# Graph layer rewritten in strips of 512 rows, with row sums of the adjacency taken from natural rows on ScalarE

## What was changed

The graph layer now goes in eight strips of 512 rows. A strip's degrees are taken from natural rows on ScalarE, with no halving on GpSimd: all 4096 columns for strip 0, all but the first 512 for strip 1, all but the first 1024 for the other six (51 loads of 1 MB where 40 were). What is left comes from the transposed blocks with j < 2, summed on VectorE and turned into columns by TensorE. A strip's y and z use x of that strip alone, so x is prepared strip by strip. Inverse roots are worked out on VectorE (an integer guess and three Newton steps) with no ScalarE square root. y stays in `acc`, and the eviction of a strip's first sum adds the diagonal's own term. Loops over blocks are unrolled into one script; the products of the last seven groups finish row strips one at a time, and ELU, layernorm and logits of a finished strip run beside the next strips' products. GpSimd only issues transfers there. The last group's end is cut into two pairs of tiles. Eight expert weights instead of six are loaded at the end of the layer. The ring stays at four slots.

```diff
-NPAIR = NB // 2
-PT = 2 * SUB
 RING = 4
-EARLY = 6
+EARLY = 2 * RING
+NATURAL = [0, 1, 2, 2, 2, 2, 2, 2]
...
+def pieces_of(t):
+    at, width = NATURAL[t] * BW, N - NATURAL[t] * BW
+    tiles = [t * SUB + r for r in range(SUB)]
+    out = []
+    while width >= SLOT // 2 + BW:
+        big = min(SLOT, width)
+        out += [Piece(t, [(n, at, big)]) for n in tiles]
+        at, width = at + big, width - big
+    if width:
+        together = max(1, SLOT // width)
+        out += [Piece(t, [(n, at, width) for n in tiles[k:k + together]]) for k in range(0, SUB, together)]
...
+        fill = {1: (0, [1]), 2: (1, [2])}
+        order = [(0, 0)]
+        for t in range(1, NB):
+            head[t] = [(t, t - 1)]
+            if t - 1 in fill:
+                i, js = fill[t - 1]
+                head[t] += [(i, j) for j in js]
+            if t >= 2:
+                head[t].append((t, t - 2))
+            tail[t] = [(t + 1, j) for j in range(t - 1)] if t + 1 < NB else [(0, j) for j in range(2, NB - 1)]
+            order += head[t] + tail[t] + [(t, t)]
+        ends = [(0, [7]), (6, [7]), (5, [6, 7]), (4, [5, 6, 7]), (3, [4, 5, 6, 7]), (1, [3, 4, 5, 6, 7]),
+                (2, [3, 4, 5, 6, 7])]
...
+            each = -(-len(pieces) // len(front)) if pieces else 0
+            for b in front:
+                multiply(b)
+                for piece in pieces[:each]:
+                    out.append(("piece", piece))
...
+            for k in tail[t]:
+                multiply(blocks[k])
+            multiply(d)
...
+        def sum_rows(p):
+            act.wait_ge(raw_loaded[p.slot], 16 * p.load)
+            line = raw[:, p.slot, :, :].rearrange("p a i -> p (a i)")
+            for k, (tile, at, width) in enumerate(p.runs):
+                run = line[:, k * width:(k + 1) * width]
+                far = int(at > NATURAL[p.t] * BW)
+                act.activation(run, run, ACT.Copy, accum_out=sum_a[:, tile, far:far + 1]).then_inc(summed_a, 1)
...
+        def evict(g):
+            dve.wait_ge(block_done, g.blocks[-1].n + 1)
+            if g.n:
+                dve.wait_ge(acc_added, g.n)
+            if g.whole:
+                for k in range(SUB):
+                    n = g.i * SUB + k
+                    last = dve.scalar_tensor_tensor(acc[:, n, :], acc[:, n, :], dinv[:, n:n + 1],
+                                                    ps_prod[:, g.buf, k, :], ALU.mult, ALU.add)
+                last.then_inc(acc_added, 1)
...
+        def product(b):
+            pe.wait_ge(a_low, b.n + 1)
+            if b.first and b.group.before:
+                pe.wait_ge(acc_added, b.group.before.n + 1)
...
+            for sub in range(SUB):
+                if b.diagonal:
+                    pe.wait_ge(z_low, b.i * SUB + sub + 1)
+                for i in range(SUB):
+                    last = partial(b, sub, i)
+            last.then_inc(block_done, 1)
```

More of the change, by code:

```diff
@@ L40 @@
 WIDTHS = dict(ident=P, before=P, lane=P, tile=SLOTS, expert=E, step=NT, column=CW, row=1)
[L43 to L77, removed]
 def const_slices():
@@ L97, in step, with __init__ @@
         self.eng.wait_ge(self.sem, self.n)
+class Piece:
+    def __init__(self, t, runs):
+        self.t, self.runs = t, runs
+        self.width = runs[0][2]
 class Block:
[L103 to L110, removed]
@@ L113, in blocks_of, with __init__ @@
[L113 to L127, removed]
-    return out
+    def __init__(self, i, j):
+        self.i, self.j = i, j
+        self.diagonal = i == j
+        self.sums = j < NATURAL[i]
+        self.first = self.closes = False
@@ new lines, with __init__, scripted, multiply @@
+class Plan:
+    def __init__(self):
+        blocks = {(i, j): Block(i, j) for i in range(NB) for j in range(NB)}
+        self.pieces = [pieces_of(t) for t in range(NB)]
+        fill = {1: (0, [1]), 2: (1, [2])}
+        order = [(0, 0)]
+        runs = {t: [(t, j) for j in range(t + 1)] for t in range(NB)}
+        groups = [Group(t, [blocks[k] for k in runs[t]], True, t == NB - 1) for t in range(NB)]
+        head, tail = {}, {}
+        for t in range(1, NB):
[3 more added lines that the diff above has]
+                head[t] += [(i, j) for j in js]
+                groups.append(Group(i, [blocks[i, j] for j in js], False, False))
+            if t >= 2:
[4 more added lines that the diff above has]
+                (2, [3, 4, 5, 6, 7])]
+        for i, js in ends:
+            order += [(i, j) for j in js]
+            groups.append(Group(i, [blocks[i, j] for j in ((2, 3, 4, 5, 6, 7) if i == 0 else js)], False, True))
+        self.mult = [blocks[k] for k in order]
+        assert len(set(order)) == NB * NB
+        for n, b in enumerate(self.mult):
+            b.n = n
+        for g in groups:
+            g.blocks.sort(key=lambda b: b.n)
+        self.groups = sorted(groups, key=lambda g: g.blocks[-1].n)
+        taken = {}
+        for n, g in enumerate(self.groups):
+            g.n = n
+            g.blocks[0].first, g.blocks[-1].closes = True, True
+        for g in sorted(groups, key=lambda g: g.blocks[0].n):
+            free = [k for k in range(2) if k not in taken or taken[k].blocks[-1].n < g.blocks[0].n]
+            free.sort(key=lambda k: taken[k].n if k in taken else -1)
+            g.buf = free[0]
+            g.before = taken.get(g.buf)
+            taken[g.buf] = g
+            for b in g.blocks:
+                b.group = g
+        self.ending = [g for g in self.groups if g.ends]
+        self.units = [Unit(u, g.i * SUB, SUB) for u, g in enumerate(self.ending[:-1])]
+        tile = self.ending[-1].i * SUB
+        self.units += [Unit(len(self.units) + q, tile + q * YT, YT) for q in range(SUB // YT)]
+        self.script = self.scripted(blocks, head, tail)
+        self.numbered()
+    def scripted(self, blocks, head, tail):
+        end = self.mult[-1].n
+        before, after = {}, {}
+        for g in self.groups:
+            if g is not self.ending[-1]:
+                before.setdefault(min(g.blocks[-1].n + 2, end + 1), []).append(("evict", g))
+        e = d = 0
+        for unit, g in zip(self.units, self.ending[:-1]):
+            e = max(g.blocks[-1].n + 2, e + 2)
+            d = max(e + 1, d + 2)
+            for kind, n in (("exp", e), ("relu", e + 1), ("x2", d), ("norm", d + 1), ("turn", d + 2),
+                            ("turned", d + 4), ("logit", d + 4)):
+                after.setdefault(min(n, end), []).append((kind, unit))
+        out = []
+        def multiply(b):
+            out.extend(before.get(b.n, []))
+            if b.diagonal and not b.sums:
+                out.append(("load", b))
+            if b.diagonal and b.i < 3:
+                out.extend([("split", b), ("z", b.i), ("product", b)])
+            elif b.diagonal:
+                out.extend([("z", b.i), ("split", b), ("product", b)])
+            else:
+                out.extend([("load", b), ("split", b), ("product", b)])
+            out.extend(after.get(b.n, []))
+        for t in range(NB):
+            d = blocks[t, t]
+            if t == 0:
+                p = self.pieces[0]
+                out += [("x", 0), ("first", 0)] + [("load", d)] * d.sums + [("prep", 0)]
+                for k, piece in enumerate(p):
+                    out.append(("piece", piece))
+                    if k in (2, 5):
+                        out.append(("x", 1 + k // 3))
+                    if k in (4, 7):
+                        out.append(("prep", 1 + k // 6))
+                multiply(d)
+                continue
+            early = {1: (3, 4), 2: (5, 6, 7)}.get(t, ())
+            if t < 3 and d.sums:
+                out.append(("load", d))
+            pieces, front = list(self.pieces[t]), [blocks[k] for k in head[t]]
+            each = -(-len(pieces) // len(front)) if pieces else 0
+            for b in front:
+                multiply(b)
+                for piece in pieces[:each]:
+                    out.append(("piece", piece))
+                    if early:
+                        out.append(("x", early[0]))
+                        out.append(("prep", early[0]))
+                        early = early[1:]
+                del pieces[:each]
+            if t >= 3 and d.sums:
+                out.append(("load", d))
+            for k in tail[t]:
+                multiply(blocks[k])
+            multiply(d)
+        for b in self.mult[self.mult.index(blocks[NB - 1, NB - 1]) + 1:]:
+            multiply(b)
+        out.extend(before.get(end + 1, []))
+        return out
+    def numbered(self):
+        n_run = n_sum = 0
+        self.sums_by = [0] * NB
+        free_at = {}
+        for at, (kind, what) in enumerate(self.script):
+            if kind == "piece":
+                free_at[what] = at
+                n_run += len(what.runs)
+                what.n_run = n_run
+            if kind == "load" and what.sums:
+                n_sum += 1
+                what.n_sum, what.older_sum = n_sum, self.sums_by[what.i]
```

(257 more changed lines are left out.)

579 lines of the change are left out of this document (99 added, 480 removed).

## The program it belongs to

```python
def _L0_gnn_ref(x, adj, w):
    A = adj + jnp.eye(adj.shape[0], dtype=adj.dtype)
    deg = jnp.sum(A, axis=1)
    d_inv_sqrt = jax.lax.rsqrt(deg)
    A_hat = A * d_inv_sqrt[:, None] * d_inv_sqrt[None, :]
    return jax.nn.elu((A_hat @ x) @ w)
# x is (4096, 256), adj (4096, 4096), w (256, 256), all float32
x = x + _L0_gnn_ref(_layernorm(x, axis=-1), adj, L0_gnn_w)
x = x + _L0_ffn_ref(_layernorm(x, axis=-1)[None], ...)[0]   # 8 experts, top 2
```

## Baseline

| what | value |
|---|---|
| median time of the runs | 935.28 us |
| profiled execution: span (this execution's own time) | 929.2 us |
| TensorE busy | 726.0 us (78%) |
| VectorE busy | 640.7 us (69%) |
| ScalarE busy | 367.9 us (40%) |
| GpSimd busy | 370.4 us (40%) |
| high part of a block, ScalarE L398 | 64 of 1,913 ns |
| low part of a block, VectorE L586 | 64 of 2,429 ns |
| natural-row loads / transposed-block loads | 40 / 64, 1 MB each |

### One profiled run, no edit

The page is one execution under the profiler, slowest core; times in us unless marked ns, Lnnn a source line. Parts: engine busy times, 40 slices in busy tenths (PEclk is TensorE's granted clock), DMA queues, the critical chain, the costliest instruction groups (busy, mean ns, idle before and its releaser), DMA issues. The chain is left out here.

```text
span 929.2 us, 15648 instructions
## 1 busy us (share of the span) xinstructions
PE 726.0 (78%) x5340; PEld 678.7 (73%) x5341; DVE 640.7 (69%) x931; ACT 367.9 (40%) x559; POOL 370.4 (40%) x260
## 2 busy tenths in 40 slices
PE   2664997998999999998999141269999999999900
PEld 2554997998999999998898141248878888888700
DVE  5997757589754899857676859945555555555546
ACT  2569676562454333443543522312222222222223
POOL 2471230037000455027764824535555555555400
PEclk9997997999999999998999555579999999999955
DMA  9679897785467554465552343222222222222169
GB/s 334 233 272 355 326 391 286 272 337 206 166 228 274 195 195 166 159 226 182 182 194 78 114 148 106 108 86 69 73 66 73 69 72 69 68 69 71 58 214 340
DMA packets 58048, 165.59 MB, mean 178 GB/s; under 512 B 5968, under 2 KB 31824, under 8 KB 49552
## 3 DMA queue, kind: packets, MB, share of 16 engines
q1 hardware_dynamic: 45872, 138.98, 41.3%
q0 software_dynamic: 7776, 21.77, 7.5%
q10 hardware_dynamic: 4352, 4.20, 1.3%
HBM read 147.23 MB, written 17.69 MB: 177 GB/s over the span
## 5 line engine op out<-in xcount | busy, mean ns | idle before, releaser
L802 PE MATMUL ps_prod<-w1r,w2l 128*128 128x256 f32 (+1 forms) x2048 | 378.9, 287 | 33.4 <-DVE w1l L616 19.3
L802 PEld LDWEIGHTS ps_prod<-w1r,w2l 128*128 128x128 f32 x2048 | 325.6, 195 | 35.7 <-issue 17.3
L802 PE MATMUL ps_prod<-w1l,w2l 128*128 128x256 f32 (+1 forms) x1024 | 292.6, 286 | 0.0
L586 DVE TENSOR_TENSOR w2l<-raw,w2l 128x2048 fp32r<-128x2048 f32 x64 | 155.3, 2429 | 80.4 <-ACT w2l L398 79.5
L802 PEld LDWEIGHTS ps_prod<-w1l,w2l 128*128 128x128 f32 x1024 | 199.7, 195 | 0.0
L398 ACT ACTIVATE w2l<-raw 128x2048 fp32r<-128x2048 f32 x64 | 122.4, 1913 | 167.0 <-PE ps_prod L802 167.0
L1249 POOL DMA_INDIRECT parts<-yo,dst x71 | 70.1, 987 | 116.2 <-DVE yo L1306 115.8
L1276 ACT ACTIVATE hr<-ps_ht 128x512 fp32r<-128x512 f32 x71 | 42.4, 597 | 117.6 <-PE ps_ht L1363 117.6
L1355 PE MATMUL ps_o<-w2r,hr 128*128 x284 | 85.5, 301 | 4.1 <-issue 2.5
L1241 POOL DMA_INDIRECT xg<-rows,ids x71 | 69.0, 972 | 33.3 <-PE ps_xt L1343 15.8
L1355 PE MATMUL ps_o<-w2l,hr 128*128 x284 | 80.3, 283 | 0.0
(11 more groups left out here) (151 smaller groups left out, 1243.9 us busy)
## 6 DMA issues: line engine op xcount, KB each, us to landing
raw<-adj_in SPq DMA_DIRECT2D x64, 1024.0 KB, 4.9
raw<-adj_rows_in SPq DMA_DIRECT2D x40, 1024.0 KB, 6.8
y<-parts SPq DMA_DIRECT2D x32, 256.0 KB, 8.8
b1a<-w_in SPq DMA_DIRECT2D x10, 512.0 KB, 3.5
acc<-x_in SPq DMA_DIRECT2D x4, 1024.0 KB, 11.5
rows<-sum_v SPq DMA_DIRECT2D x16, 256.0 KB, 2.4
out<-acc ACTq DMA_DIRECT2D x16, 256.0 KB, 5.8
z<-x_in POOLq DMA_DIRECT2D x12, 256.0 KB, 3.2
```

The source lines that it names most:

```text
L586: dve.tensor_tensor(al[:, k, :, :], raw[:, b.slot, :, :], ar[:, k, :, :].bitcast(F32), ALU.subtract).then_inc(a_low, 1)
L802: last = pe.matmul(ps_prod[:, strip, i, :], lhs, rhs, start=(half == 0 and i % 2 == 0 and sub == 0 and q == 0), stop=(half == 1 and sub == ...
```

## Timing with the edit

New time over old: 1.108, so slower.

The changed kernel takes 1,035.8 us (median of 4 runs, 1,032.3 to 1,040.8) against 934.7 us of the kernel before, measured again on the same chip: a ratio of 1.108 (95% interval 1.104 to 1.112), 101 us slower. 876 us were predicted.

What follows compares the result with a forecast made beforehand. The graph layer was taken as a transfer-bound fill, TensorE-bound products and a tail: products end near 43 + 364 + 67 = 474 us, 32 us earlier, the tail saves 25 us, together 57 us, about 878 us. Forecast 876 us, range 845 to 905.

Steps and rivals of the forecast that it cites:

- Start of the products: Beginning of the graph layer: first products start near 43 us, where they started near 86 us.
- the fill: Graph layer's first part, bound by transfers: 11.5 MB at 339 GB/s, 34 us, then some 9 us before products start.
- The floor: Graph layer's products: 169 matmuls take 20 us where nothing stops them, so 3,072 take 364 us.
- the allowance of 67 us: Among the products: added to 364 us for strip stalls, logits and column sums, so products end near 474 us.
- 15 us together with the logits: Among the products: column sums and logits counted at 15 us in all.
- The 16 us at strip 1: Among the products: stall at strip 1, whose two products need 9 loads, 27 us against 11 us of TensorE.
- some 6 us for each later strip: Among the products: stall at each of six later strips, from bunched pieces that four slots cannot hold ahead.
- Tail: From the last eviction to the logits: 16 us instead of 41 us.
- the gain of 25 us: Tail of the graph layer: 25 us saved with one strip left, cut in pairs, and no GpSimd pass.
- The sum itself: Shift of the logits, the rest of the kernel unchanged: 57 us earlier, about 878 us.
- The strongest way: Head blocks of strips 2 to 7: loads, sums and splits through four slots stall TensorE, 1,050 us; slower overall 0.06.

## Afterwards

### Why the prediction was wrong

**Main cause.** Two things that the new order put on TensorE between the products made other engines wait, in strict program order, and each cost some 50 us of the 101 us lost. The first is the column sums. They are 13 us of work in all, 1.84 us at strip 3, but stood behind every product queued before the strip's diagonal (its product with its own rows, the first that needs its z), while VectorE had their input ready 22 us earlier (strip 3). TensorE then ran dry for 8.2 us before each diagonal of strips 3 to 7, and ScalarE stood still for 13.5 to 15.2 us, with it the release of slots and the loads. Moving the column sums of six strips forward in TensorE's order, and nothing else, took the kernel from 1,035.8 to 982.8 us: 53 us. The second is the preparation of x: the kernel before did it ahead of the products, the changed one does five of eight strips between them. With all of it left out for strips 3 to 7 the kernel took 985.5 us, 50 us less; with only ScalarE's and VectorE's shares left out and TensorE's work kept, 993.9 us, 42 us less. In the trace ScalarE waits 48.4 us for TensorE in these preparations, up to 9.3 us at a time for transposes queued behind a product, and works 11.4 us on them; how the 42 us divide between that order, the preparation's own chain and the engines' work, no run shows. With both left out or moved the kernel took 929.5 us, 0.994 of the kernel before. Together the two are as large as the loss; but the second was work left out, so the run shows what it costs where it stands and not that all of it can be won back.

The Trainium skill, in PSUM — Partial Sum Buffer, section Engine vs sequencer instructions, says that the queues of ScalarE, VectorE and GpSimd are strictly first in, first out and that matmuls start in program order. The trace of the changed kernel agrees: the column sums' input was ready at 196.3 us, and TensorE began them at 218.6 us, behind the last product queued before them, while VectorE waited 8.97 us for them.

**Start of the products.** The prediction put the first product near 43 us, 34 us for 11.5 MB at the old rate and 9 us for sum, inverse root and split, against 86 us before. It was 58.8 us, against 87.8 us before: 29 us earlier instead of 43. Both terms failed. The first 25 us moved 251 GB/s, not 339, and ScalarE ended its last sum of strip 0 at 42.7 us. Behind that stood not 9 but 16 us:

```profile
40.67 1.90 ACT L439 ACTIVATE raw<-raw 128x2048 f32<-128x2048 f32 x1
...
50.57 0.60 ACT L430 ACTIVATE acc<-ps_y 128x512 f32<-128x512 f32 x1 [3.08 <-PE ps_y L678]
51.07 1.90 ACT L445 ACTIVATE w2l<-raw 128x2048 fp32r<-128x2048 f32 x1
57.63 1.71 ACT L451 ACTIVATE w1r<-acc,dinv 128x256 fp32r<-128x256 f32 x4 [4.66 <-DVE dinv L517]
```

In ScalarE's order the preparation of strip 0 stands ahead of strip 0's sums, that of strip 1 among them, and that of strip 2 behind the last, ahead of the first split (42.6 to 51.2 us). Each holds waits for TensorE, 1.8 to 6.7 us but for one. The prediction left them out of the fill. This rests on the trace; no run moved them.

**Among the products.** The floor was right: 169 matmuls in 20 us still, 364 us for all. The step that failed is the allowance of 67 us over that floor for stalls, logits and column sums. From the first product to the last eviction it took 561 us, 197 over the floor: 111 us in which TensorE stood idle, 50 us of its other work (column sums, preparation, logits), and 36 us by which the products ran slower than the floor. Before, the same three were 24, 16 and 15 us. The column sums had been counted as work of TensorE's, 15 us together with the logits, never as something that VectorE, ScalarE and the loads wait for; and the preparation, moved from ahead of the products to between them, was not in the sum at all. Two stalls were foreseen with about the right size. The 16 us at strip 1 were put down to transfers and are in part luck: TensorE waited 19.2 us before that diagonal, but up to there ScalarE had waited 2.8 us for loads and 17.1 us for TensorE in two preparations. The other, some 6 us for each later strip from bunched loads and four slots, was foreseen rightly. Of that kind are four waits of 4.7 to 5.6 us behind the head blocks (the blocks among which a strip's natural rows are loaded) of strips 4 to 7, and with a fifth slot they were 0.7 to 1.6 us.

The Trainium skill, in Perfetto Trace Analysis, section Optimization Strategy, says that the same gap coming again and again on the engine that should be full can mean that there is too little room for the next tile. Here that holds for one of two such gaps: with a fifth slot the one behind the head blocks nearly went, and the 8.22 us before the diagonals of strips 3 to 7 stayed at 8.22.

**The clock.** TensorE's product time grew from 379 to 400 us for the same 3,072 matmuls, which was not in the sum. The products alone in the changed kernel, before, in and behind the wait of 8.22 us that ended at 228.62 us:

```profile
208.00:218.00 10.00, 10.00 (x86) 10.00 (x85) 1.00 0.71 253
221.00:228.00 7.00, 0.00 (x0) 0.00 (x0) 0.59 0.00 1
229.00:231.00 2.00, 2.00 (x11) 2.00 (x11) 0.50 0.78 168
...
233.00:237.00 4.00, 4.00 (x35) 4.00 (x35) 1.00 0.97 377
```

Behind the idle time the granted clock is 0.50, the level of 1.2 GHz, and 11 matmuls take 2 us; a few us later it is 1.00 again, 35 in 4 us.

**Tail.** From the last eviction to the logits 16 us were estimated and 18.5 measured, against 41 before. But the prediction took all that starts from the logits as unchanged, and that step failed: routing started 17 us behind the logits, 1 us before, so that the gain of 25 us that was counted fell to 6. The layer ends when GpSimd has made the low parts of eight expert weights, 635 to 654 us, queued behind the last row store; before, six of them ran beside the tail. This rests on the timeline; no run moved them. The sum itself gave 878 us, 2 us from the forecast.

**The way it could end slower.** The strongest way, with 6 in 100 for all ways to end slower, was put as 14 stalls of 15 us at the head blocks of strips 2 to 7, 1,050 us. That the time came near that number is chance: the waits for splits were 14 too, but of 76.5 us in all, and the longest stood before the diagonals, for the column sums and not for loads. The run with the column sums moved and the preparation of strips 3 to 7 left out, 929.5 us, is still 53 us above the 876 us predicted. Its first product starts at 61.2 us, 18 late; from there to the last eviction it takes 458 us where 431 were counted; and routing starts 17 us behind the logits. Those 27 us among the products were not taken apart further.

### What to carry to other kernels

When work is cut into finer strips, each strip brings its own hand-overs between engines; ask for each of them what stands ahead of the producer in its queue, not only how long the producer takes. Put a small result that others wait for as early in its engine's order as its input allows, and keep the engine that frees buffers from waiting in the same queue for something that only a full product queue can give. Where a gap repeats, try one more buffer: what stays the same, as the 8.22 us did here, has another cause.

### What the runs showed of the hardware

VectorE's low part of a block (128x2048) took 2.29 us each time in the changed kernel, whose GpSimd only issues transfers beside it. Before, most of the 64 took the same, but seven took 2.5 to 4.5 us, each while GpSimd worked too (two of 4.48 us, from 213.25 and 221.00 us on, while GpSimd added up blocks).

Taking all degrees from natural rows cost 13 MB more to load and removed the column sums and the waits of 8.2 us: 1,010.0 us against 1,035.8 us, with the DMA engines busy 0.6 of the time among the products of the slower kernel.
